# Turned one-hots of the attention stage made in the message stage, stored, and loaded per graph

**Profiler page.** The page is one execution under the profiler, slowest core; times in us unless marked ns, Lnnn a source line. Parts: engine busy times, 40 slices in busy tenths (PEclk is TensorE's granted clock), DMA queues, the critical chain, the costliest instruction groups (busy, mean ns, idle before and its releaser), DMA issues.

```text
span 2982.9 us, 45866 instructions
## 1 busy us (share of the span) xinstructions
PE 2393.2 (80%) x15374; PEld 1772.5 (59%) x15374; DVE 1723.5 (58%) x3789; ACT 1016.1 (34%) x1975; POOL 1916.6 (64%) x1896
## 2 busy tenths in 40 slices
PE   4627998989998989636797969787888979797967
PEld 2316777777777777524565656565655656565644
DVE  3552333323333333267878787877878787878733
ACT  2441111111111111121453535354545445453625
POOL 3217777777777777357676767675766666676702
PEclk8658999999999999867898989998998989898979
DMA  7543444444444444467555455555564555556400
GB/s 176 168 131 112 121 120 121 120 121 120 120 121 120 121 120 121 126 206 229 155 155 167 135 177 146 166 151 170 148 181 134 165 153 155 162 150 182 115 14 8
DMA packets 173500, 416.19 MB, mean 140 GB/s; under 512 B 32182, under 2 KB 83828, under 8 KB 172904
## 3 DMA queue, kind: packets, MB, share of 16 engines
q0 software_dynamic: 107328, 321.62, 37.4%
q1 hardware_dynamic: 64566, 85.10, 9.0%
q10 hardware_dynamic: 1442, 7.33, 1.0%
HBM read 381.01 MB, written 32.88 MB: 139 GB/s over the span
## 4 chain that ended last, share of the span: by engine, by line
PE 33%; DVE 11%; issue 5%; DMA 3%; ACT 2%; POOL 2%; DVEq 0%; ACTq 0%; POOLq 0%
PE banks L1824 22%; PE banks L1808 9%; DMA kv_rows<-kv_table,kv_stage 3%; POOL kv_rows L1514 2%; DVE kv_rows L1633 2%; PE banks L1796 2%; DVE score_raw L1666 2%; DVE prod L1659 1%; DVE x_tile L1777 1%; DVE wide L1723 1%; ACT parts L1601 1%; DVE st L1695 1%; ACT wide L1600 1%; PE banks L1846 1%; DVE wide L1748 0%
## 5 line engine op out<-in xcount | busy, mean ns | idle before, releaser
L1514 POOL DMA_INDIRECT kv_rows<-kv_table,kv_stage x800 | 859.8, 1075 | 299.5 <-issue 215.2
L738 POOL DMA_INDIRECT rows<-hn_table,src_stage x800 | 757.8, 947 | 276.9 <-issue 239.1
L857 PE MATMUL banks<-w_parts,agg 128*125 128x384 f16 x4320 | 751.7, 332 | 0.0
L857 PEld LDWEIGHTS banks<-w_parts,agg 128*125 128x125 f16 x4320 | 585.8, 139 | 106.9
L1808 PE MATMUL banks<-kv_rows,hot_node 128*125 128x264 f32 x1600 | 451.0, 431 | 151.2 <-DVE kv_rows L1633 110.0
L1808 PEld LDWEIGHTS banks<-kv_rows,hot_node 128*125 128x125 f32 x1600 | 324.0, 210 | 236.5 <-issue 157.8
L795 DVE TENSOR_TENSOR agg<-banks,agg 128x450 f16<-128x450 f32 x200 | 125.3, 627 | 587.1 <-ACT agg L755 587.1
L1533 POOL TENSOR_TENSOR parts<-wide,parts 128x500 f16<-128x500 f32 x200 | 242.9, 1225 | 302.8 <-ACT parts L1601 301.9
L755 ACT ACTIVATE agg<-banks 128x450 f16<-128x450 f32 x200 | 111.7, 558 | 719.1 <-PE banks L843 715.2
L1600 ACT ACTIVATE wide<-banks,bn_bias,bn_scale 128x500 f32<-128x500 f32 x320 | 244.9, 765 | 228.8 <-PE banks L1824 224.4
L843 PE MATMUL banks<-hot,rows 128*128 128x108 f16 (+2 forms) x3200 | 215.8, 223 | 129.7 <-DMA rows<-hn_table,src_stage 129.4
(11 more groups left out here) (214 smaller groups left out, 2197.5 us busy)
## 6 DMA issues: line engine op xcount, KB each, us to landing
loc_rows<-node_in_window SPq DMA_DIRECT2D x40, 640.0 KB, 5.8
rows<-hn_table,src_stage POOLq DMA_INDIRECT x800, 3.7
kv_rows<-kv_table,kv_stage POOLq DMA_INDIRECT x800, 3.9
kv_table<-kvo SPq DMA_DIRECT2D x40, 250.0 KB
relation_weights<-res SPq DMA_DIRECT2D x12, 576.0 KB
weights_back<-relation_weights SPq DMA_DIRECT2D x9, 768.0 KB, 9.8
x_in<-in_x POOLq DMA_DIRECT2D x10, 500.0 KB, 14.9
hn_table<-hl SPq DMA_DIRECT2D x10, 500.0 KB
```

The lines of the kernel that those rows point to most:

```text
L738: p.indirect_dma_start(out=rows[b % RING][:, k, :], out_offset=None, in_=t["tab"], in_offset=bass.IndirectOffsetOnAxis(ap=stage[q][:, col: ...
L857: m = e.matmul(cps[g % 2][h][0:GN, 0:HC], agg[g % 2][:, pa, kc, r, :], w[:, r, kc, pw, h * HC:(h + 1) * HC], start=(first == 0), stop=(fir ...
L1514: p.indirect_dma_start(out=kv[b % RK][:, k, :], out_offset=None, in_=t["kv"], in_offset=bass.IndirectOffsetOnAxis(ap=stage[h][:, col:col + ...
```

**Old kernel.**

- time, median of 3 runs: 2986.58 us (2986.0 to 2987.98)
- the profiled execution's own time: 2985.93 us
- its span in the profile: 2982.9 us
- TensorE busy: 2393.2 us, 80%
- VectorE busy: 1723.5 us, 58%
- ScalarE busy: 1016.1 us, 34%
- GpSimd busy: 1916.6 us, 64%
- mean DMA rate: 140 GB/s

**Reference program.**

```python
hn = graph_norm(h, gn1_w, gn1_b, gn1_ms)
Q = rel_graph_conv(hn, src, dst, etype, q_bases, q_comb, q_bias).reshape(N, H, dh)
K = rel_graph_conv(hn, src, dst, etype, k_bases, k_comb, k_bias).reshape(N, H, dh)
V = rel_graph_conv(hn, src, dst, etype, v_bases, v_comb, v_bias).reshape(N, H, dh)
score = jnp.sum(K[src] * Q[dst], axis=-1, keepdims=True)
score = jnp.exp(jnp.clip(score / np.sqrt(dh).astype(np.float32), -10.0, 10.0))
wV = jax.ops.segment_sum(score * V[src], dst, num_segments=N)
z = jax.ops.segment_sum(score, dst, num_segments=N)
attn = (wV / (z + 1e-06)).reshape(N, D)
h1 = attn @ O_w + O_b
h2 = graph_norm(h1, gn2_w, gn2_b, gn2_ms)
out = jax.nn.relu(h2 @ ffn1_w + ffn1_b) @ ffn2_w + ffn2_b
...
# then, on the rows with out added: eight experts of three products each, mixed by a softmax
h = jnp.einsum('bfd,edh->bfeh', x, W1) + b1
h = jax.nn.relu(_bn(h, g1, be1, m1, v1))
h = jnp.einsum('bfeh,ehk->bfek', h, W2) + b2
h = jax.nn.relu(_bn(h, g2, be2, m2, v2))
y = jnp.einsum('bfeh,ehd->bfed', h, Wo) + bo
```

**Patch.** In the message stage, each graph's window rows (one row of 512 node numbers for each of its 125 nodes) are loaded, the vector engine compares them with the node's number in its block, and the result, 125 x 512 in 16 bits, is stored to a new table in device memory beside Q, K and V. The constant `nid` becomes the partition's number modulo 25 instead of modulo 64. In the attention stage the load of window rows and the 200 compares are gone; the turned one-hots of a whole graph are loaded twice (partitions 0 to 24 and 64 to 88) into two buffers that `prepare_ffn` has cleared, and TensorE reads them there. Its table of dense products is the same.

```diff
@@ -75,6 +75,7 @@
             attn=nc.dram_tensor("attention_rows", [N, D], F32, kind="Internal").ap(),
             qt=nc.dram_tensor("q_table", [N, 2, D], F16, kind="Internal").ap(),
             lrow=nc.dram_tensor("node_in_window", [NT * 128], F16, kind="Internal").ap(),
+            hotT=nc.dram_tensor("turned_one_hots", [N, WIN], F16, kind="Internal").ap(),
             wdr=nc.dram_tensor("relation_weights", [R, D, 3 * D], F32, kind="Internal").ap(),
             ident=keep("ident", [128, 128], F32),
             flag=keep("flag", [1, 1], I32),
@@ -179,7 +180,8 @@
         blk = sb("blk", [128, 4], I32)
         blkf = sb("blkf", [128, 2], F32)
         off = sb("off", [HB, 2], F32)
-        nodei = sb("nodei", [128, 2], I32)
+        nodei = sb("nodei", [128, 3], I32)
+        nodef = sb("nodef", [128, 2], F32)
         ioti = sb("ioti", [128, GBIN], I32)
 
         bases = sb("bases", [128, 3, NH, D], F32)
@@ -306,6 +308,7 @@
                 p.iota(blk[:, 1:2], [[1, 1]], base=0, channel_multiplier=205).then_inc(pool, 1)
                 p.iota(nodei[:, 0:1], [[1, 1]], base=0, channel_multiplier=1).then_inc(pool, 1)
                 p.iota(ioti[:], [[1, GBIN]], base=0, channel_multiplier=0).then_inc(pool, 1)
+                p.iota(nodei[:, 1:2], [[1, 1]], base=0, channel_multiplier=41).then_inc(pool, 1)
                 p.memset(t["key"][:, NT:], -1.0)
                 p.memset(t["loc"][:, NT:], -1.0)
                 p.memset(t["src"][:, NT:], 0)
@@ -444,14 +447,15 @@
 
                 def constants():
 
-                    v.wait_ge(pool, 11)
+                    v.wait_ge(pool, 12)
                     v.tensor_copy(t["iota"][:], ioti[:])
-                    v.tensor_single_scalar(nodei[:, 1:2], nodei[:, 0:1], 63, ALU.bitwise_and)
+                    v.tensor_single_scalar(nodei[:, 2:3], nodei[:, 1:2], 10, ALU.arith_shift_right)
                     v.tensor_single_scalar(blk[:, 2:3], blk[:, 1:2], 10, ALU.arith_shift_right).then_inc(edge, 1)
                     v.wait_ge(edge, 3)
-                    v.tensor_copy(t["nid"][:], nodei[:, 1:2])
+                    v.tensor_copy(nodef[:], nodei[:, 0:3:2])
                     v.tensor_copy(blkf[:], blk[:, 0:3:2]).then_inc(edge, 1)
                     v.wait_ge(edge, 4)
+                    v.scalar_tensor_tensor(t["nid"][:], nodef[:, 1:2], float(-BN), nodef[:, 0:1], ALU.mult, ALU.add)
                     v.tensor_single_scalar(off[:, 0:1], blkf[0:HB, 0:1], float(-BN), ALU.mult)
                     v.tensor_single_scalar(off[:, 1:2], blkf[0:HB, 1:2], float(-GN), ALU.mult).then_inc(edge, 1)
                     v.wait_ge(edge, 5)
@@ -684,6 +688,10 @@
         kvo = [sb(f"kvo{k}", [GN, 2 * D], F32) for k in range(2)]
         qo = [sb(f"qo{k}", [GN, 2, D], F16) for k in range(2)]
 
+        locb = [sb(f"loc_rows{k}", [GN, WIN], F16) for k in range(2)]
+        turned = [sb(f"turned_hot{k}", [GN, WIN], F16) for k in range(2)]
+        loc_loaded = [sem(f"loc_rows_loaded{k}") for k in range(2)]
+        turned_ready = sem("turned_hot_ready")
         q_low, sync_ticks = sem("q_low"), sem("sync_ticks")
         lb = sem("bias_loaded")
         gathered = [sem(f"gathered{k}") for k in range(RING)]
@@ -714,15 +722,35 @@
                 sp.sem_inc(kvo_free, C_RING)
                 for k, n in enumerate(("q", "k", "v")):
                     sp.dma_start(bias[:, k * D:(k + 1) * D], row(a[f"{n}_bias"], GN)).then_inc(lb, 16)
-                with sp.Fori(0, NG // 2) as i:
+                lrow = t["lrow"].rearrange("(w e) -> w e", e=WIN)
+
+                def load_loc(graph, k):
+
+                    sp.dma_start(locb[k][:], lrow[bass.ds(graph * BPG, BPG), :].unsqueeze(1).broadcast_to([BPG, BN, WIN])
+                                 ).then_inc(loc_loaded[k], 16)
+
+                def store_graph(graph, k, more):
+
+                    sp.wait_ge(kv_ready, graph + 1 + C_RING)
+                    sp.dma_start(t["kv"][bass.ds(graph * GN, GN), :], kvo[k][:]).then_inc(stored, 16)
+                    sp.wait_ge(q_low, graph + 1)
+                    sp.sem_inc(sync_ticks)
+                    sp.dma_start(t["qt"][bass.ds(graph * GN, GN), :, :], qo[k][:]).then_inc(stored, 16)
+                    sp.wait_ge(turned_ready, graph + 1)
+                    sp.sem_inc(sync_ticks)
+                    sp.dma_start(t["hotT"][bass.ds(graph * GN, GN), :], turned[k][:]).then_inc(stored, 16)
+                    if more:
+                        load_loc(graph + 2, k)
+                    sp.wait_ge(stored, 48 * (graph + 1))
+                    sp.sem_inc(kvo_free)
+
+                for k in range(2):
+                    load_loc(k, k)
+                with sp.Fori(0, NG // 2 - 1) as i:
                     for g in range(2):
-                        sp.wait_ge(kv_ready, 2 * i + g + 1 + C_RING)
-                        sp.dma_start(t["kv"][bass.ds((2 * i + g) * GN, GN), :], kvo[g][:]).then_inc(stored, 16)
-                        sp.wait_ge(q_low, 2 * i + g + 1)
-                        sp.sem_inc(sync_ticks)
-                        sp.dma_start(t["qt"][bass.ds((2 * i + g) * GN, GN), :, :], qo[g][:]).then_inc(stored, 16)
-                        sp.wait_ge(stored, 32 * (2 * i + g + 1))
-                        sp.sem_inc(kvo_free)
+                        store_graph(2 * i + g, g, True)
+                for graph in range(NG - 2, NG):
+                    store_graph(graph, graph % 2, False)
 
             @block.gpsimd
             def _(p):
@@ -808,8 +836,16 @@
                     v.scalar_tensor_tensor(qo[g % 2][:, 1, :], qkv[g % 2][:, 0:D], 0.0, qo[g % 2][:, 0, :],
                                            ALU.max, ALU.subtract).then_inc(q_low, 1)
 
+                def turn_hot(graph, g):
+
+                    v.wait_ge(loc_loaded[g % 2], 8 * (graph - g % 2 + 2))
+                    v.wait_ge(kvo_free, graph + 1)
+                    v.tensor_scalar(turned[g % 2][:], locb[g % 2][:], t["nid"][0:GN, :], None, ALU.is_equal
+                                    ).then_inc(turned_ready, 1)
+
                 def body(graph, g):
 
+                    turn_hot(graph, g)
                     for b in range(BPG):
                         if b + 2 < BPG:
                             make_hot(graph + 1, g + 1, b + 2)
@@ -826,6 +862,7 @@
                     if b >= 2:
                         low(0, 0, b - 2)
                 bodies(v, body)
+                turn_hot(NG - 1, NG - 1)
                 finish(NG - 1, NG - 1)
 
             @block.tensor
@@ -1252,7 +1289,7 @@
                 p.memset(k["mixp"][:], 0.0)
                 for h in k["hot"]:
                     p.memset(h[:], 0.0)
-                for q in k["qw"]:
+                for q in k["qw"] + k["hotT"]:
                     p.memset(q[:], 0.0)
 
             @block.scalar
@@ -1346,14 +1383,13 @@
         mixp = sb("mix_padded", [GN, 128], F32)
         hot = [] if general else [sb(f"hot_node{k}", [128, TPB, GN], F32) for k in range(RK)]
         qw = [] if general else [sb(f"q_window{k}", [128, BPG, D], F16) for k in range(2)]
+        hotT = [] if general else [sb(f"hot_nodeT{k}", [128, BPG, WIN], F16) for k in range(2)]
         prepare_ffn(nc, ps, a, t, dict(we=we, wo=wo, w1=w1, w2=w2, wr=wr, bo=bo, rb=rb, par=par, bsc=bsc, bbi=bbi,
-                                       gnp=gnp, upb=upb, epsc=epsc, mixp=mixp, hot=hot, qw=qw), pre)
+                                       gnp=gnp, upb=upb, epsc=epsc, mixp=mixp, hot=hot, qw=qw, hotT=hotT), pre)
 
         if not general:
             kv = [sb(f"kv_rows{k}", [128, TPB, 2 * D], F32) for k in range(RK)]
             stage = [sb(f"kv_stage{k}", [128, BS // 2 * TPB], I32) for k in range(2)]
-            locb = [sb(f"loc_rows{k}", [128, BPG * WIN], F16) for k in range(2)]
-            hotT = [sb(f"hot_nodeT{k}", [128, WIN], F16) for k in range(2)]
             prod = sb("prod", [128, TPB, D], F32)
             raw = [sb(f"score_raw{k}", [128, TPB * H], F32) for k in range(2)]
             clip = sb("score_clip", [128, 2, TPB * H], F32)
@@ -1380,10 +1416,9 @@
 
         gathered = [sem(f"kv_gathered{k}") for k in range(RK)]
         q_loaded = [sem(f"q_window_loaded{k}") for k in range(2)]
-        loc_loaded = [sem(f"loc_rows_loaded{k}") for k in range(2)]
-        names = ("staged", "hot_ready", "hotT_ready", "q_ready", "prod_ready", "raw_ready", "shifted", "clipped",
+        names = ("staged", "hot_ready", "q_ready", "prod_ready", "raw_ready", "shifted", "clipped",
                  "exp_ready", "weighted", "summed", "z_ready", "attn_ready")
-        (staged, hot_ready, ht_ready, q_ready, prod_ready, raw_ready, shifted, clipped, exp_ready, weighted,
+        (staged, hot_ready, q_ready, prod_ready, raw_ready, shifted, clipped, exp_ready, weighted,
          summed, z_ready, attn_ready) = (sem(n) for n in names)
         x_loaded, stored, ticks = sem("x_loaded"), sem("out_stored"), sem("ticks2")
         PE = Steps(sem("tensor_steps"), PRODUCTS)
```

(28 more changed lines are left out.)

**Predicted.** TensorE was taken as busiest in the attention stage, with the vector engine its partner, and GpSimd's gather issue as the message stage's pace. Terms 14 + 10 - 4 = 20 us off 2986.6 gave 2966 us, range 2944 to 2985.

**After the run.** Change in run time: -0.35%.

The kernel went from 2985.76 us (2977.97 to 2987.98) to 2974.55 us (2969.29 to 2977.05), each the median of 9 runs: a ratio of 0.9965, 95% interval 0.9955 to 0.9976. That is 11.2 us faster, inside the forecast range and a little over half of the 20 us that the sum gave.

A forecast was written before the change was run, and what follows sets the result against it.

The forecast's parts named there:

- The vector engine partners TensorE in the attention stage: Attention stage: removing 103.2 us of one-hots gains 1.5 us a period where the vector engine leads, 14 us in all.
- The lighter transfers: Attention stage: 390 KB less per graph gains 7 us in the opening without dense products, 3 us for the first load.
- The message stage costs 3 us, in its gathers: Message stage, paced by gather issue on GpSimd: one more store and load a graph cost 0 to 5 us, say 3.
- clearing the new buffers: Extra clearing of the buffers for the turned one-hots: hidden, or costs 1 us.
- The strongest way to a slower kernel: Message-stage gathers each stretch 0.03 us, 24 us over 800, only 14 us kept: near 2997 us; chance of slower 0.08.

**Why the prediction was right in direction and too high in size.**

The kernel became 11.2 us faster; the forecast was 20 us. **The main cause is that the vector engine's compares left the attention stage**: with a compare of the same shape put back behind each K product of the changed kernel, read by nobody, the kernel took 2985.93 us, 11.4 us more than the 2974.55 us of the changed kernel and within 0.2% of the old one. With the compares there, all else that the change did, gains and costs together, comes to about nothing.

The compares are not the only thing on which the gain hangs. With the old 640 KB load put back beside the new loads, and no compares, the kernel took 2986.55 us, 12.0 us more, so this too takes the whole gain away. The two don't add: together they would be 23.4 us of a gain of 11.2 us. That kernel moves more than either the old or the changed one, and the old kernel with the load alone lightened was not run, so how much the load's removal gave remains open.

- *The vector engine partners TensorE in the attention stage, and 103.2 us less work there gain some 14 us.* Right in kind, 11.4 us measured. TensorE's idle time ahead of its sums fell from 151.2 to 128.4 us without the compares, and with them put back it was 143.3 us. By itself that figure does not follow the time: with the load put back it was 130.2 us in a kernel 12.0 us slower, as the wait moves on to TensorE's look-ups of Q. Some nine tenths of the freed time were worth nothing. Over some 96 us of each 160 us step the dense products keep TensorE busy, and that part took 96.3 us before and 96.2 us after. This part is not quite free of the compares: with them put back it took 97.0 us in every step. Whether the 11.4 us are the compares' own time or also the slower issue of gathers beside them (1073 ns each for 1035 ns) was not parted.
- *The lighter transfers gain 10 us, 7 us in the first step and 3 us at its start.* This is the step that failed. It read the chain's pieces of 6.07 and 7.14 us at the gathers as time that a lighter neighbour gives back. The first step went from 122.7 to 121.3 us, and the way from the message stage to the first K product from 55.6 to 56.0 us: 1.0 us for both together. Putting the 640 KB load back made that way 4.6 us longer and the first step 3.1 us shorter (118.2 us), 1.5 us for both. In the gathers' waits of 6 and 7 us the load had no visible part. What the load put back does cost lies in the later steps, 11.3 us over eight of them, which the forecast left to its range.
- *The message stage costs 3 us, in its gathers.* Right in size, but at another place. In five profiled executions with the added load, compare and store the stage ended between 1241.3 and 1244.2 us, in two without them at 1239.2 and 1238.4 us, so it costs 2 to 6 us. GpSimd issues the 800 gathers in the same time (757.8 and 758.1 us busy before and after); the last one starts 0.7 us earlier (1213.9 for 1214.6 us), and the last product 2.1 us later. The 4.4 us of clearing the new buffers are hidden.
- *Nothing was said of the branch.* This is the missing term. A step ends with the vector engine's branch back to the top of its loop. From there to the top it took 4.1 us on average in the old kernel and 5.6 us in the changed one, and the K product's wait there went from 11.4 to 23.6 us over seven turns. That the place of the code decides was shown by moving the loop alone: with 238 idle instructions ahead of it the vector engine went on after 0.3 us in every turn, and the eight steps took 1262.4 us in place of 1271.8 us (the whole took 2971.71 us, as the first K product came 11.2 us later). The transfers of instructions on one queue, 31 in six turns of the changed kernel, were gone as well: the wait is one for code. So 9.4 us more are to be had in these steps, on top of the 12.7 us gained. The changed kernel paid this wait, and the old one a shorter one. How much of the 9 us between the forecast and the result is due to the longer wait alone was not isolated: the wait for the gathers fell from 20.6 to 5.9 us at the same time, and with the wait at the branch gone it was 20.7 us again.

The Trainium skill, "Runtime: NRT & Kernel Launch", section "Instruction fetch mechanics", says that a taken branch whose target has left the two pages of code that an engine holds, 16 KiB or 256 instructions each, waits for a transfer of that page. The trace agrees in kind: 0.3 us at one place of the loop and means of 4.7 to 7.0 us at others, for a loop of 357 instructions. It differs in size: the 31 transfers on the queue in question moved 0.25 MB, 8 KB each. By the page's 256 instructions in 16 KiB that is an estimated 128 instructions. The traces fit this smaller piece. Moved by 128 instructions, the loop has its transfers at the same times behind the branch as unmoved (0.6, 3.9, 9.0, 35.0 and 93.5 us, for 0.3, 3.3, 8.4, 34.6 and 93.3 us at one turn) and a like wait (5.9 and 5.6 us); moved by 64 it has them at other times (2.2, 8.1, 16.9, 62.7 and 128.5 us) and waits 4.7 us. Why one place needs no transfer was not tested further. That the transfer of the code shares the way with other transfers fits the wait of 7.0 us with the 640 KB load put back, against 5.6 us without, and is not shown apart from that.

The strongest way to a slower kernel, gathers of the message stage stretched by 0.03 us each, did not come: their mean went from 947 to 948 ns.

**What to carry to other kernels.**

Work taken off the partner of the bottleneck can be worth far less than its busy time, here 11.4 of 103.2 us; read it stretch by stretch, above all where this engine leads. Don't expect back a transfer's wait by making its neighbour lighter: put each part of the change back by itself, and don't add up what the parts cost, since here two of them cost the whole gain each. A change that alters an engine's instruction count moves every loop behind it in the code: look at the time between branch and loop top on each engine in both traces, since 4 to 7 us a turn can appear or vanish without any work having changed, and count the transfers of instructions there. And before counting on such a wait, look at what waits in its shadow: here removing some 23 us of it gained 9 us, because the gathers took the rest.

**What the runs showed that was not expected.**

- The place of a loop in the code: three places gave 4.7 to 5.9 us between branch and loop top (the changed kernel and its shifts by 64 and 128), a fourth 0.3 us (a shift by 238), with the same work. A shift by 128 leaves the transfers of code at the same places in the loop, a shift by 64 does not, so a trial with 64 or less tells more than one with 128.
- The compares also slow the gathers' issue in the attention stage. With them a gather took 1075 ns of GpSimd on average (859.8 us in all); without them 1035 ns, and 1039 to 1048 ns in the other kernels without them:

```profile
L1549 POOL DMA_INDIRECT kv_rows<-kv_table,kv_stage x800 | 827.6, 1035 | 313.8 <-issue 209.7 <-PE banks L1827 73.9 <-ACT kv_stage L1577 24.7
```

  With the compares put back it was 1073 ns, while the compare itself averaged 542 ns against a median near 345 ns, some reaching over 2 us. The Trainium skill, "GPSIMD Engine Reference", section "Specifications", lists GpSimd's way to the on-chip memory as shared with the vector engine; these means agree with that. GpSimd waited more for TensorE afterwards, 73.9 us for 49.3 us before, so it is no part of the gain that can be named.
- The part of a step that TensorE leads, from the normed rows to the store of the output, comes in two lengths, 97.0 or 95.3 us before and 96.7 or 95.0 us after. The windows of two steps after, at the same place in each, show the granted clock at 0.83 in one and 1.00 in the other, so that part of the first lies at the lower level of 1.2 GHz; in both TensorE had just stood idle for 2.6 us, waiting for the vector engine's sum:

```profile
1816.00:1826.00 10.00, 7.43 (x30) 4.09 (x28) 5.57 (x10) 6.34 (x11) 8.29 (x9) 0.83 0.56 159
1826.00:1883.00 57.00, 55.12 (x351) 39.71 (x348) 44.48 (x69) 30.78 (x58) 38.40 (x36) 1.00 0.50 141
...
1977.00:1986.00 9.00, 6.67 (x39) 4.84 (x40) 6.41 (x10) 5.73 (x10) 7.54 (x8) 1.00 0.60 172
```

  The step with 0.83 took 96.7 us there, the one with 1.00 took 95.0 us. Within each length the change took off 0.3 us, but five of seven steps after had the long one and four of seven before, so this part gained nothing.
